# Splitting only the queries' weight pieces in the mixer, and feed-forward block 0 in turn 0

### What is the reference?

```python
K = exp(dtA[:, :, None] * t); h = 2 * real(einsum('chn,hnl->chl', Cc, K))      # 32 x 64 x 1024
n = layernorm(h)
q, k, v = rotary(n @ wq.T), rotary(n @ wk.T), n @ wv.T                        # 32 heads of 32
h = h + (softmax(causal(q @ k.T * scale)) @ v) @ wo.T                         # 64 tokens an image
w[o, i] = lut[o, code(qweight)[o, i]]                                         # 4-bit codes
h = h + layernorm(h) @ w.T + bias
```

### Which lines change?

The mixer splits pieces 0 to 7, one in every second chunk. All other pieces go through eight staging places, the four of `w_stage` and the four of `o_stage`. After the mixer the rows of tile 0 are issued first and pieces 12 to 15 behind them, which wait for no place; the later pieces wait for places. Turn -1 splits pieces 8 to 28 and 30 (8 to 13 ahead of its first product), turn 0 splits 29 and 31. The transposes and the split of feed-forward block 0, and the index of block 1, move from the end of turn -1 into turn 0, behind the second chunk of scores; the exponents, masks and terms of turn 0 are reordered for it. TensorE waits for pieces 0 to 7 before the queries, for 8 to 15 before the keys, and as before for 16 to 23 before the values.

```diff
+        def staged(m):
+            if m // STAGES in (3, 6):
+                return o_stage[m % STAGES], S[f"o_loaded_{m % STAGES}"], 16 * (m // STAGES // 3)
+            return w_stage[:, m % STAGES], S[f"w_loaded_{m % STAGES}"], 16 * (1, 2, 3, 0, 4, 5, 0, 6)[m // STAGES]
...
# SP
+            for n in range(CHUNKS):
+                if n + STAGES < CHUNKS:
+                    load_c_chunk(n + STAGES, n % STAGES)
+                if n % 2 == 0:
+                    load_piece(n // 2 + STAGES, n // 2)
+                mixer_store(n, n % 2)
...
             load_h(0)
-            load_pieces(CHUNKS + STAGES, 3 * KT)
+            for n in range(STAGES):
+                load_piece(KT + 4 + n)
+            for n in range(STAGES):
+                load_piece(2 * KT + n, KT + n)
             load_words(0)
             load_lut(0)
             sp.wait_ge(S["xt_pe"], 2)
             load_h(1)
+            for n in range(STAGES):
+                load_piece(3 * KT + n, KT + 4 + n)
+            for n in range(STAGES):
+                load_piece(2 * KT + 4 + n, 2 * KT + n)
             sp.wait_ge(S["dq_step"], DQ)
             load_words(1)
+            for n in range(STAGES):
+                load_piece(3 * KT + 4 + n, 2 * KT + 4 + n)
# TensorE
                 if att:
                     score_chunk(1)
+                    if isinstance(t, int) and t == 0:
+                        weight_transposes(0)
...
                 if qkv:
+                    if not att:
+                        pe.wait_ge(S["w_lo"], 2 * KT)
                     product(G[2], x_t, K, 0, S["k_pe"], FRONT)
...
-                weight_transposes(u)
                 if att:
+                    weight_transposes(u)
                     output(t, 1)
# ScalarE, ahead of turn -1; turn 0
-            for m in range(2 * KT + 1, 2 * KT + 6):
-                piece_hi(m // STAGES, m % STAGES)
+            for m in range(KT + 1, KT + 7):
+                piece_hi(m)
...
+                        piece_hi(29)
+                        piece_hi(31)
+                        exps(0)
+                        dq_hi(0, 0, False)
...
                 scale_half(u, 0, G[0], S["q_pe"], S["q_scaled"])
+                if isinstance(t, int) and t == 0:
+                    exps(1)
+                    act.wait_ge(S["w_lo"], PIECES)
+                    dq_comb_hi(0, 0, False)
+                    dq_terms(0, 2)
...
                 dq_terms(2, 4)
                 scale_half(u, 1, G[1], S["q_pe"], S["q_scaled"])
# VectorE, mixer; turn -1; turn 0
-                    piece_lo(n, k)
+                    if par == 0:
+                        piece_lo(n // 2)
...
                 if not att:
+                    pieces_lo(KT + 6, 2 * KT + 2)
                     dq_index(0)
                     dq_masks(0, 4)
-                    pieces_lo(20, 22)
+                    rotate_half(u, 0, G[0], S["q_scaled"], S["q_rotated"])
                     norm_stats_b(1)
+                    piece_lo(18)
                     norm_b(1)
+                    rotate_half(u, 1, G[1], S["q_scaled"], S["q_rotated"])
                     dq_masks(4, 8)
+                    pieces_lo(19, 21)
                     lo8(q_t, M[0], M[1], S["qt_hi"], S["qt_lo"], 2 * u, 1.0)
                     rotate_half(u, 0, G[2], S["k_scaled"], S["k_rotated"])
+                    pieces_lo(21, 23)
+                    dq_masks(8, 12)
+                    piece_lo(23)
                     rotate_half(u, 1, G[0], S["k_scaled"], S["k_rotated"])
...
                     lo8(x_t, M[0], M[1], S["xt_hi"], S["xt_lo"], 2, XS)
-                    dq_index(1)
-                    dq_lo(u, j, odd)
                     return
...
+                masked(0)
+                if start:
+                    masked(1)
+                    piece_lo(29)
+                    piece_lo(31)
+                    summed(0)
+                    dq_index(1)
+                    dq_lo(0, 0, False)
+                    rotate_half(u, 0, G[0], S["q_scaled"], S["q_rotated"])
+                    summed(1)
+                    dq_masks(0, 4)
+                    masked(2)
+                    dq_comb_lo(0, 0, False)
...
# GpSimd, turn 0: normed(1) ahead of dq_adds(1, 2)
```

More of the change, by code:

```diff
@@ L266, in _, with load_piece @@
                 sp.dma_start(dst, a[name]).then_inc(S["const_loaded"], 16)
[L268 to L278, removed]
+            def load_piece(m, over=None):
+                if over is not None:
+                    sp.wait_ge(S["w_lo"], over + 1)
+                stage, loaded, _ = staged(m)
+                sp.dma_start(stage, a["w_t"][m]).then_inc(loaded, 16)
             def load_c_chunk(n, slot, first=False):
@@ L292, in _ @@
             for m in range(STAGES):
[L293 to L305, removed]
+                load_piece(m)
+            for n in range(CHUNKS):
[4 more added lines that the diff above has]
+                mixer_store(n, n % 2)
             for par in range(2):
@@ L394, in _ @@
             load_h(1)
-            for n in range(4):
-                sp.dma_start(o_stage[n], a["w_t"][3 * KT + n]).then_inc(S[f"o_loaded_{n}"], 16)
+            for n in range(STAGES):
+                load_piece(3 * KT + n, KT + 4 + n)
+            for n in range(STAGES):
+                load_piece(2 * KT + 4 + n, 2 * KT + n)
             sp.wait_ge(S["dq_step"], DQ)
             load_words(1)
-            for slot in range(STAGES):
-                load_piece(3 * KT + STAGES + slot, slot, since=3 * KT)
+            for n in range(STAGES):
+                load_piece(3 * KT + 4 + n, 2 * KT + 4 + n)
             sp.wait_ge(S["w_lo"], 3 * KT + 2)
@@ L663, in _ @@
             pe.wait_ge(S["xt_lo"], 2)
-            pe.wait_ge(S["w_lo"], 2 * KT)
+            pe.wait_ge(S["w_lo"], KT)
             body(-1, False, True, False, 0, 0)
@@ L736, in _ @@
             cosine("y2", im, YC, 1.0)
[L738 to L771, removed]
+            def piece_hi(m):
+                stage, loaded, count = staged(m)
+                act.wait_ge(loaded, count)
+                nc.scalar.activation(weights[:, m, 0], stage, ACT.Copy, scale=WS).then_inc(S["w_hi"], 1)
+            piece_hi(0)
+            for n in range(CHUNKS):
+                par = n % 2
+                if par:
+                    piece_hi((n + 1) // 2)
+                for b in range(2):
+                    act.wait_ge(S["mixed"], 2 * n + b + 1)
+                    if n >= 2:
+                        act.wait_ge(S[f"h0_stored_{par}"], 16 * (n // 2))
+                    elif b == 0:
+                        act.wait_ge(S["table_ready"], 7)
+                    nc.scalar.activation(h0_stage[:, par, 2 * b:2 * b + 2].rearrange("p h l -> p (h l)"),
+                                         banks[2 * par + b][:, :], ACT.Copy).then_inc(S["h0_copied"], 1)
@@ L871, in body @@
                     if isinstance(t, int) and t == 0:
-                        act.wait_ge(S["w_lo"], PIECES)
-                    dq_comb_hi(t, j if odd else j - 1, not odd)
+                        piece_hi(29)
+                        piece_hi(31)
+                        exps(0)
+                        dq_hi(0, 0, False)
+                    else:
+                        dq_comb_hi(t, j if odd else j - 1, not odd)
                 if not qkv:
@@ L895, in body @@
                 if not att:
-                    piece_hi(5, 2)
+                    for m in range(KT + 7, 2 * KT + 2):
+                        piece_hi(m)
                     dq_terms(0, 2)
-                    piece_hi(5, 3)
+                    scale_half(u, 0, G[0], S["q_pe"], S["q_scaled"])
+                    piece_hi(18)
                     dq_terms(2, 4)
-                    scale_half(u, 0, G[0], S["q_pe"], S["q_scaled"])
                     scale_half(u, 1, G[1], S["q_pe"], S["q_scaled"])
[L903 to L907, removed]
+                    piece_hi(19)
+                    dq_terms(4, 5)
+                    piece_hi(20)
+                    dq_terms(5, 7)
                     hi8(q_t, M[0], M[1], S["qt_pe"], S["qt_hi"], 2 * u, 1.0)
                     scale_half(u, 0, G[2], S["k_pe"], S["k_scaled"])
-                    dq_terms(7, 9)
+                    piece_hi(21)
+                    piece_hi(22)
+                    dq_terms(7, 8)
+                    piece_hi(23)
+                    dq_terms(8, 9)
                     scale_half(u, 1, G[0], S["k_pe"], S["k_scaled"])
-                    o_piece_hi(3)
+                    piece_hi(24)
                     dq_terms(9, 11)
-                    o_piece_hi(4)
+                    piece_hi(25)
                     dq_terms(11, 12)
                     values_half(u, 0, G[1])
-                    o_piece_hi(5)
+                    piece_hi(26)
                     dq_terms(12, 13)
                     hi8(k_t, M[2], M[3], S["kt_pe"], S["kt_hi"], 2 * u, 1.0)
+                    piece_hi(27)
                     dq_terms(13, 14)
-                    o_piece_hi(6)
```

(68 more changed lines are left out.)

### Where does the old version spend its time?

The page is one execution under the profiler, slowest core; times in us unless marked ns, Lnnn a source line. Parts: engine busy times, 40 slices in busy tenths (PEclk is TensorE's granted clock), DMA queues, the critical chain, the costliest instruction groups (busy, mean ns, idle before and its releaser), DMA issues.

```text
span 1113.1 us, 21202 instructions
## 1 busy us (share of the span) xinstructions
PE 1042.2 (94%) x7392; PEld 555.7 (50%) x7392; DVE 842.7 (76%) x1607; ACT 513.1 (46%) x833; POOL 602.9 (54%) x518
## 2 busy tenths in 40 slices
PE   0795979999999999999999999999999988999998
PEld 0674435555555555554545555555545444455553
DVE  8997897768696868777686968687776858877764
ACT  6354565463645445454536354454545353222221
POOL 1573557574655647374746556473747463645441
PEclk9998899999999999999999999999999999999999
DMA  3587431322323132213222221323142246342301
GB/s 102 191 299 267 172 77 36 115 53 64 77 72 75 53 83 79 86 33 115 48 67 75 72 75 51 84 78 88 29 119 49 68 127 270 153 152 76 114 39 76
DMA packets 59420, 110.13 MB, mean 99 GB/s; under 512 B 14192, under 2 KB 32752, under 8 KB 59376
## 3 DMA queue, kind: packets, MB, share of 16 engines
q1 hardware_dynamic: 59376, 109.56, 31.3%
HBM read 51.85 MB, written 31.59 MB: 75 GB/s over the span
## 4 chain that ended last, share of the span: by engine, by line
PE 45%; DVE 21%; POOL 15%; issue 12%; ACT 4%; DMA 1%; POOLq 0%; DVEq 0%; ACTq 0%; SPq 0%
PE bank L461 25%; PE bank L684 13%; POOL s_work L1529 9%; PE bank L452 4%; POOL s_work L1538 4%; DVE s_work L1255 3%; DVE s_work L1099 3%; POOL s_work L1533 2%; DVE s_work L1224 2%; ACT s_work L826 2%; DVE s_work L1231 1%; DVE s_weights L1077 1%; DVE s_work L1227 1%; ACT s_work L845 1%; DVE s_work L1104 1%
## 5 line engine op out<-in xcount | busy, mean ns | idle before, releaser
L461 PE MATMUL bank<-s_weights,s_work 128*128 128x512 f16 x3072 | 694.4, 381 | 3.5 <-DVE s_work L1112 2.5
L461 PEld LDWEIGHTS bank<-s_weights,s_work 128*128 128x128 f16 x3072 | 294.2, 98 | 338.5 <-issue 6.7
L1529 POOL TENSOR_TENSOR s_work<-s_work 128x512 f32<-128x512 f32 x240 | 318.0, 1325 | 94.1 <-ACT s_work L845 82.2
L845 ACT ACTIVATE s_work<-s_work 128x512 f32<-128x512 uint16 x256 | 178.7, 716 | 127.9 <-POOL s_work L1529 75.1
L684 PE MATMUL bank<-s_weights 128*128 128x512 f16 x672 | 147.5, 379 | 0.0
L819 ACT ACTIVATE s_work<-s_work 128x512 f32<-128x512 f32 x64 | 40.4, 631 | 158.4 <-POOL s_work L1533 158.4
L1143 DVE SCALAR_TENSOR_TENSOR s_work<-bank,s_work 64x512 f16<-64x512 f32 x64 | 44.1, 689 | 80.4 <-ACT s_work L790 79.9
L684 PEld LDWEIGHTS bank<-s_weights 128*128 128x128 f16 x672 | 65.8, 98 | 76.1
L1533 POOL TENSOR_TENSOR s_work<-s_work 128x512 f32<-128x512 f32 x64 | 66.8, 1044 | 62.4 <-DVE s_work L1227 62.4
L1255 DVE TENSOR_SCALAR s_work<-s_work 128x512 uint16<-128x512 uint16 x256 | 96.6, 437 | 2.2 <-ACT s_work L845 2.1
L1516 POOL TENSOR_TENSOR s_work<-s_work,s_eps 128x1 f32<-128x1 f32 x16 | 5.4, 335 | 151.8 <-DVE s_work L1122 151.8
(11 more groups left out here) (117 smaller groups left out, 1188.5 us busy)
## 6 DMA issues: line engine op xcount, KB each, us to landing
s_work<-h_scratch SPq DMA_DIRECT2D x48, 512.0 KB, 4.0
s_work<-s_work SPq DMA_DIRECT2D x384, 64.0 KB, 2.0
s_work<-in_w_t SPq DMA_DIRECT2D x32, 512.0 KB, 4.8
h_scratch<-s_work SPq DMA_DIRECT2D x32, 512.0 KB, 3.1
out_h<-s_work SPq DMA_DIRECT2D x16, 512.0 KB, 2.6
wf_scratch<-s_work SPq DMA_DIRECT2D x7, 896.0 KB, 6.0
s_weights<-wf_scratch SPq DMA_DIRECT2D x7, 896.0 KB, 11.9
s_work<-in_c_t SPq DMA_DIRECT2D x16, 128.0 KB, 3.3
```

The lines of the kernel that those rows point to most:

```text
L461: last = nc.tensor.matmul(bank[:, :], x[:, xp, k], w(k, wp, half), start=(k == 0 and n == 0), stop=(k == KT - 1 and n == 2))
L845: nc.scalar.activation(dq_term[:, v % 2] if v else dq_w, dq_mask[:, v % 4], ACT.Copy, scale=dq_lut[:, v:v + 1]).then_inc(S["dq_termed"], 1)
L1529: Gp.tensor_tensor(dq_w, dq_w, dq_term[:, v % 2], ALU.add).then_inc(S["dq_sum"], 1)
```

### What were the times without the change?

| | before |
|---|---|
| measured, median of 3 | 1115.27 us |
| profiled execution, its time and its span | 1114.9 us, 1113.1 us |
| PE busy | 1042.2 us (94%) |
| DVE busy | 842.7 us (76%) |
| POOL busy | 602.9 us (54%) |
| ACT busy | 513.1 us (46%) |
| DMA, mean over the span | 99 GB/s |

### What was predicted before the run?

From turn 1 on TensorE is nearly always busy, so only turn 0's start and TensorE's waits in it count. Mixer -6, turn -1 +6.5 and turn 0 +4.5 give about +5 us: 1120 us, range 1110 to 1126.

### What happened to the run time?

Change in run time: +1.2%.

The changed kernel takes 1129.01 us (median of 4, 1127.77 to 1129.73) against 1115.15 us of before (median of 4 too): a ratio of 1.0125 (95% interval 1.0112 to 1.0137), 13.9 us slower.

What follows compares the result with a forecast made beforehand.

Steps and rivals of the forecast that it cites:

- The direction: Whole kernel: the change makes it slower, chance 0.63, against faster 0.29 and same 0.08.
- Both terms of loss in the sum: Turn -1 and turn 0: losses of 6.5 us and 4.5 us, set against 6 us gained in the mixer.
- The mixer's gain: Mixer: fewer splits on VectorE let a pass fall from about 4.00 to some 3.55 us, about 6 us over 13 passes.
- Turn -1 was to pay back 6.5 us: Turn -1: eight more pieces loaded, rounded and split there put turn 0's first product 0.5 us later than 155.21.
- The first transposed tile: Turn -1: roundings ahead of it end with the third freshly loaded piece instead of the second, about 2 us more.
- The values' product waited: Turn -1: it waits for eight late pieces, the last behind masks that hang on GpSimd's sums; no separate size.
- Turn 0 was to lose 4.5 us: Turn 0: inserted splits, index and residual, 2.4 + 3.7 + 0.8 us on VectorE, leave some 4.5 us of TensorE waiting.
- what VectorE's slack would hide: Turn 0: VectorE's small slack hides part of the inserted work, leaving some 4.5 us of TensorE waiting.
- the rival: Turn 0, from a follow-up's forecast: ScalarE's second scaling behind the first terms and late splits cause the delay; 1125 us or more.
- the strongest case for the other side: Turns -1 and 0: pieces land as fast as in the mixer, turn 0 starts 5 us earlier, about 1111 us; faster 0.29.

### Why was the prediction wrong?

The direction was right, and the time was lost in turn -1 and in turn 0, as forecast. Both terms of loss in the sum were too small (6.5 us forecast and 8.7 us measured, 4.5 us and 9.9 us), and the time, 1129.0 us, lies above the range (1110 to 1126) and above the 1120 us given.

**The mixer's gain was sized right.** Six us were forecast from a pass of 3.55 us; the pass went from 4.00 to 3.6 us and the mixer ended 5.8 us earlier. A split cost more than its own 1.22 us there: GpSimd's pair of products took 3.02 us beside one and 2.09 us without.

**Turn -1 was to pay back 6.5 us; it paid 8.7.** The first transposed tile lost about 1 us, not the 2 us forecast (the first product came 4.8 us earlier with the mixer 5.8 us earlier). The values' product waited 6.4 us for splits behind masks, as said, and then ran at a granted clock of 0.72, 7.35 us where the same product of before took 5.2 us at 1.00. But that wait did not set the start of turn 0: with the last values' piece alone split ahead of the masks, the product started 2.2 us earlier and turn 0 at 158.07 us, as in the changed kernel (158.12), behind 15 us of VectorE without a gap. What the prediction missed lies elsewhere. The block's 15 sums on GpSimd started at 122.0 us, before at 121.3 us, although the mixer had ended 5.8 us earlier. Their head waits in GpSimd's order for the statistics of the next tile, and the change had put these behind the first rotation on VectorE, with more splits ahead of them. With the statistics alone moved back ahead of the rotation (in the kernel with the block put back and the two splits moved ahead) the sums started at 119.2 us instead of 122.4 us, turn 0 3.2 us earlier, and the time fell from 1121.2 to 1118.4 us. With most of the values' residuals left out instead, turn 0 started 60.3 us behind the mixer's last eviction and not 66.7 us; 2.3 us of this are sums that started earlier, so the moved VectorE work counts by itself too, with some 4 us (an estimate from these two runs).

**Turn 0 was to lose 4.5 us; it lost 9.9.** This is the step that failed. The prediction counted 2.4 + 3.7 + 0.8 us of inserted VectorE work (two splits, index, residual) and took off what VectorE's slack would hide. The slack was not where it was needed: VectorE sat idle for 5.6 us ahead of the first scores, where the index and residual had stood before, and from 166.7 us to 182.1 us, with the inserted work, it had no gap. That work also took longer than counted, 8.3 us instead of 6.9 us. The second sum of exponentials stood at 177.9 us (166.6 us before), and TensorE waited 0.85 + 3.18 + 1.99 + 0.51 = 6.5 us. The other 3.4 us were not in the sum at all. About 0.5 us are the block's transposes, now in the turn, and some 2.5 us go with the clock: turn 0's first product ran 5.08 us at a granted clock of 0.53 against 4.09 us at 0.66, and the transposes, scores and product behind the wait of 3.18 us took 5.1 us at 0.69 against 3.6 us at 1.00.

**The main cause** of the 13.9 us is this work on VectorE in turn 0, the feed-forward block's index and residual, with the two splits, ahead of what TensorE needed next. With the block alone put back to the end of the turn before (its transposes, some 0.5 us of TensorE, went with it), the time was 1122.4 us, 6.6 us less; with the two splits also moved ahead of the first masking, 1121.2 us, turn 0 took 48.4 us instead of 56.3 us (46.4 before the change), and 1.1 us of waiting was left. That kernel is still 5.7 us slower than before: its turn 0 starts 4.4 us later and is 2.0 us longer. So the smaller part of the loss is turn -1, which used up the mixer's whole gain and more; 2.8 us of it came back with the statistics moved, and some 3 us were not taken apart further. The two splits moved ahead alone gave 1127.7 us, with executions that differ by 3.8 us, so their own share in the time is not settled. ScalarE's new order was the rival, and it has a small part: VectorE waited 1.09 us for the second scaling, in the changed kernel as with the block alone put back, where TensorE still waited 1.58 us for the fourth masking. With both edits ScalarE's scaling stands in the same place and only 1.1 us of waiting is left in the turn, so it is not the main cause.

From the strongest case for the other side, that turn 0 would start 5 us earlier and absorb the work, neither part happened.

### What carries over to other kernels?

Work that is moved off one engine's busy stretch lands in the order of an engine somewhere else: ask there what stands behind it, and whether the place it left was one in which that engine had nothing else to do. Here the index and residual left a gap of 5.6 us and went ahead of results that TensorE waited for; in the first place no wait of TensorE hung on them, in the second they cost, with the block's transposes, 6.6 us. A chain that spans engines starts at its latest head: a gain ahead of it is lost if one small operation in it stays where it was. And a wait on TensorE is to be priced with the clock behind it, not by its length alone: behind a wait of 3.18 us the same work took 1.5 us more here.

### What did the runs show of the hardware?

VectorE and GpSimd held one another up in these traces, and the one held up shows as busy. VectorE's operation on 128x64 took 4.25 us beside a GpSimd operation of 4.24 us, and 11.11 us when a memset of 6.92 us on GpSimd followed directly: it ended at 14.59, with the memset (14.54), and not between the two. Without a GpSimd operation beside it the next one of the same shape took 0.20 us. In the mixer GpSimd's pair took 2.09 us beside VectorE's products, one of whose inputs lies in a bank, and 3.02 us beside the split, whose two inputs both lie in the on-chip memory. The Trainium skill, "SBUF — State Buffer", section "Who interferes with whom", says that a VectorE instruction with two SBUF inputs contends with a GpSimd instruction that reads SBUF (SBUF is the on-chip memory). The mixer's rows agree. Of VectorE operations in a two-port mode it says that whichever of the two engines issues first blocks the other for the whole instruction; whether the operation on 128x64 runs in one, no run here shows.

TensorE's granted clock was lower behind waits: 0.72 in the product behind the wait of 6.39 us, 0.69 behind that of 3.18 us, and 0.53 in turn 0's first product behind 5.57 us, against 0.66 in the same product of before, which also followed a gap. Behind the wait of 1.99 us it was 1.00. The Trainium skill, "TensorE: Matmul & The Clock Gate", section "What's actually happening", gives the two levels as 1.2 and 2.4 GHz, set by how busy TensorE has been; these rows fit it, read as mixtures of the two.
